# Softmax row totals: from ScalarE's accumulator to TensorE products with a 0/1 matrix, inverted in four pieces

### What does this kernel compute?

```python
# x: 8 sequences of 256 tokens, 256 wide; 16 heads of 16 columns, 4 key groups
q = (x @ Wq.T).reshape(B, S, G, rep, D)
k = (x @ Wk.T).reshape(B, S, G, D)
v = (x @ Wv.T).reshape(B, S, G, D)
scores = jnp.einsum('bqgrd,bkgd->bgrqk', q, k) * scale + bias      # causal, with a distance bias
attn = jax.nn.softmax(scores, axis=-1)
o = jnp.einsum('bgrqk,bkgd->bqgrd', attn, v).reshape(B, S, Hd)
x = _layernorm(x + o @ Wo.T)
# then: sigmoid router, top 6 of 32 experts, expert and shared feed-forward, second layernorm
```

### Which lines change?

The exponentials no longer use the accumulator. `values` runs its products twice, once with v and once with a matrix of zeros and ones in the place of v, so that each row total stands in PSUM sixteen times over, in the layout of the result. VectorE inverts that 128x256 block straight from PSUM in four pieces of 64 columns, each put behind a score unit of its own or in pairs; `norm` then multiplies. The spread copy, its two transposes and the copy from PSUM are gone. For the last half of the last sequence the four pieces and `norm` come one after the other.

```diff
@@ values
-                for kb, pT in ((0, pT0), (1, pT1)):
-                    for odd in range(2):
-                        for g in (2 * pp, 2 * pp + 1):
-                            for r in (odd, 2 + odd):
-                                at, col = 64 * (g % 2) + 32 * (r // 2), HD * (1 - odd)
-                                last = pe.matmul(O_BANK[at:at + 32, P * kb:SEQ], v_sb[par][:, kb, g, col:col + 32],
-                                                 pT[g][:, r, :], start=(kb == 0 and odd == 0),
-                                                 stop=(kb == 1 and odd == 1), skip_group_check=True)
-                last.then_inc(pv_done, 2)
-                pe.wait_ge(l_wide_ready, 2 * b + pp + 1)
-                for qb in range(2):
-                    last = pe.transpose(O_BANK[:, SEQ + P * qb:SEQ + P * qb + P], l_wide[:, qb, :], ident)
-                last.then_inc(l_turned, 1)
+                def over_keys(to, weights):
+                    for kb, pT in ((0, pT0), (1, pT1)):
+                        for odd in range(2):
+                            for g in (2 * pp, 2 * pp + 1):
+                                for r in (odd, 2 + odd):
+                                    at, col = 64 * (g % 2) + 32 * (r // 2), HD * (1 - odd)
+                                    last = pe.matmul(O_BANK[at:at + 32, to + P * kb:to + SEQ],
+                                                     weights(kb, g)[:, col:col + 32], pT[g][:, r, :],
+                                                     start=(kb == 0 and odd == 0), stop=(kb == 1 and odd == 1),
+                                                     skip_group_check=True)
+                    return last
+
+                over_keys(0, lambda kb, g: v_sb[par][:, kb, g, :])
+                over_keys(SEQ, lambda kb, g: ones_w).then_inc(pv_done, 2)
@@ exps
-                                   bias=m_neg[:, u, r:r + 1], scale=-1.0,
-                                   accum_out=row_sum[b_par][:, g // 2, qb, head:head + 1]).then_inc(probs_ready, 1)
+                                   bias=m_neg[:, u, r:r + 1], scale=-1.0).then_inc(probs_ready, 1)
@@ invert, norm
-                dve.reciprocal(l_inv[:], row_sum[par][:, pp].rearrange("p q h -> p (q h)")).then_inc(l_step, 1)
...
-                dve.tensor_copy(l_wide[:].rearrange("p q (h d) -> p (q h) d", d=HD),
-                                l_inv[:].unsqueeze(2).to_broadcast([P, 4 * REP, HD])).then_inc(l_wide_ready, 1)
+                dve.wait_ge(pv_done, 2 * n + 2)
+                need(dve, normed, n)
+                for k in pieces:
+                    at = slice(P // 2 * k, P // 2 * k + P // 2)
+                    dve.reciprocal(l_inv[:, at], O_BANK[:, SEQ:2 * SEQ][:, at]).then_inc(l_inverted, 1)
...
-                dve.tensor_copy(l_rows[:], O_BANK[:, SEQ:2 * SEQ]).then_inc(l_step, 1)
-                dve.wait_ge(l_step, 2 * n + 2)
-                dve.tensor_tensor(attn_T[par][:, pp, :], O_BANK[:, 0:SEQ], l_rows[:], ALU.mult).then_inc(normed, 1)
+                dve.wait_ge(l_inverted, 4 * (n + 1))
+                dve.tensor_tensor(attn_T[par][:, pp, :], O_BANK[:, 0:SEQ], l_inv[:], ALU.mult).then_inc(normed, 1)
@@ VectorE's order, body
                         if (g, u) == (1, 0) and one_behind:
+                            invert(b - 1, 1, (0, 1))
+                        if (g, u) == (1, 1) and one_behind:
+                            invert(b - 1, 1, (2, 3))
                             norm(b - 1, o, 1)
...
-                        if (g, u) == (1, 3):
-                            invert(b, par, 0)
                         if (g, u) == (3, 0):
+                            invert(b, 0, (0, 1))
+                        if (g, u) == (3, 1):
+                            invert(b, 0, (2,))
+                        if (g, u) == (3, 2):
+                            invert(b, 0, (3,))
+                        if (g, u) == (3, 3):
                             norm(b, par, 0)
-                        if (g, u) == (3, 3):
-                            invert(b, par, 1)
@@ behind the loop
             router_piece(b - 1, 0, 0)
+            invert(b, 1, range(4))
             norm(b, 1, 1)
```

More of the change, by code:

```diff
@@ L60 @@
 PACKS_BLANK = V_BLANK + 4
+ONES_SET = PACKS_BLANK + 2
 BIG = 3.0e38
@@ L219, in build @@
         pT1 = [sb(f"pT1_{i}", [P, REP, P], F32, early) for i in range(GROUPS)]
[L220 to L223, removed]
+        ones_w = sb("ones_w", [P, 3 * HD], F32, early)
+        l_inv = sb("l_inv", [P, SEQ], F32, early)
         early.close()
@@ L276, in build @@
         qk_packed = [sem(f"qk_packed{i}") for i in range(2)]
-        l_turned, l_step = sem("l_turned"), sem("l_step")
+        l_inverted = sem("l_inverted")
         scores_ready, biased, probs_ready = sem("scores_ready"), sem("biased"), sem("probs_ready")
         pt_ready, pt_copied, pv_done = sem("pt_ready"), sem("pt_copied"), sem("pv_done")
-        l_wide_ready, normed, wo_done = sem("l_wide_ready"), sem("normed"), sem("wo_done")
+        normed, wo_done = sem("normed"), sem("wo_done")
         ln_step, ln_root, x1_ready = sem("ln_step"), sem("ln_root"), sem("x1_ready")
@@ L566, in values @@
                 need(pe, normed, 2 * b + pp)
-                for kb, pT in ((0, pT0), (1, pT1)):
-                    for odd in range(2):
-                        for g in (2 * pp, 2 * pp + 1):
-                            for r in (odd, 2 + odd):
-                                at, col = 64 * (g % 2) + 32 * (r // 2), HD * (1 - odd)
-                                last = pe.matmul(O_BANK[at:at + 32, P * kb:SEQ], v_sb[par][:, kb, g, col:col + 32],
-                                                 pT[g][:, r, :], start=(kb == 0 and odd == 0),
-                                                 stop=(kb == 1 and odd == 1), skip_group_check=True)
-                last.then_inc(pv_done, 2)
-                pe.wait_ge(l_wide_ready, 2 * b + pp + 1)
-                for qb in range(2):
-                    last = pe.transpose(O_BANK[:, SEQ + P * qb:SEQ + P * qb + P], l_wide[:, qb, :], ident)
-                last.then_inc(l_turned, 1)
+                if isinstance(b, int) and b == 0 and pp == 0:
+                    pe.wait_ge(set_up, ONES_SET)
+                def over_keys(to, weights):
[11 more added lines that the diff above has]
+                over_keys(SEQ, lambda kb, g: ones_w).then_inc(pv_done, 2)
             def project_out(b, par):
@@ L830, in copy_v, with exps @@
                                ).then_inc(v_copied, 1)
-            def exps(b, b_par, g, u):
+            def exps(b, g, u):
                 pair, qb = u // 2, u % 2
@@ L839, in exps @@
                 for r in range(2):
-                    head = REP * (g % 2) + 2 * pair + r
                     act.wait_ge(biased, 2 * unit + r + 1)
                     act.activation(probs[g % 2][qb][:, 2 * pair + r, :], s_neg[u][:, r, 0:n], ACT.Exp,
-                                   bias=m_neg[:, u, r:r + 1], scale=-1.0,
-                                   accum_out=row_sum[b_par][:, g // 2, qb, head:head + 1]).then_inc(probs_ready, 1)
+                                   bias=m_neg[:, u, r:r + 1], scale=-1.0).then_inc(probs_ready, 1)
             def copy_pt(b, g, j):
@@ L882, in body @@
                         if g < GROUPS - 1:
-                            exps(b, par, g + 1, u)
+                            exps(b, g + 1, u)
                         elif ahead:
-                            exps(b + 1, o, 0, u)
+                            exps(b + 1, 0, u)
                         if (g, u) == (at_g, 2) and two_ahead:
@@ L905, in _ @@
             for u in range(4):
-                exps(0, 0, 0, u)
+                exps(0, 0, u)
             split_q(1)
@@ L997, in _ @@
                 dve.memset(k_pack[i][0:P // 2, :, 1, :].bitcast(F32), 0.0).then_inc(set_up, 1)
+            dve.memset(ones_w[:], 0.0).then_inc(set_up, 1)
+            dve.wait_ge(set_up, PACKS_BLANK + 1)
+            dve.memset(ones_w[:, HD:2 * HD], 1.0).then_inc(set_up, 1)
             dve.memset(ones_b[:], 1.0).then_inc(set_up, 1)
@@ L1037, in copy_pt1, with invert @@
                 dve.tensor_copy(pT1[g][:].rearrange("p r t -> p (r t)"), T_BANK[3 * g % 2][:]).then_inc(pt_copied, 1)
-            def invert(b, par, pp):
+            def invert(b, pp, pieces):
                 n = 2 * b + pp
-                dve.wait_ge(probs_ready, 32 * b + 16 * pp + 16)
-                need(dve, l_wide_ready, n)
-                dve.reciprocal(l_inv[:], row_sum[par][:, pp].rearrange("p q h -> p (q h)")).then_inc(l_step, 1)
-                dve.wait_ge(l_step, 2 * n + 1)
-                need(dve, l_turned, n)
-                dve.tensor_copy(l_wide[:].rearrange("p q (h d) -> p (q h) d", d=HD),
-                                l_inv[:].unsqueeze(2).to_broadcast([P, 4 * REP, HD])).then_inc(l_wide_ready, 1)
+                dve.wait_ge(pv_done, 2 * n + 2)
[3 more added lines that the diff above has]
```

(8 more changed lines are left out.)

### Where does the old version spend its time?

The page is one execution under the profiler, slowest core; times in us unless marked ns, Lnnn a source line. Parts: engine busy times, 40 slices in busy tenths (PEclk is TensorE's granted clock), DMA queues, the critical chain, the costliest instruction groups (busy, mean ns, idle before and its releaser), DMA issues.

```text
span 521.4 us, 13073 instructions
## 1 busy us (share of the span) xinstructions
PE 460.5 (88%) x3234; PEld 381.8 (73%) x3235; DVE 367.5 (70%) x1710; ACT 319.3 (61%) x1087; POOL 232.1 (45%) x249
## 2 busy tenths in 40 slices
PE   5968887979797888798889999999999999999983
PEld 3646666757575666544379999999999999998762
DVE  4534769797979898877267777777777777770764
ACT  2877988989888989551025655555555555552034
POOL 4000000536362637477716576666666666573000
PEclk9998998989989988999899999999999999999998
DMA  6386684859596629999759855555555555423994
GB/s 202 122 197 207 134 204 110 225 133 259 168 247 167 188 70 296 290 402 415 289 159 284 251 146 166 153 163 161 154 156 161 164 159 172 123 53 153 420 412 143
DMA packets 62692, 105.30 MB, mean 202 GB/s; under 512 B 9133, under 2 KB 45746, under 8 KB 61496
## 3 DMA queue, kind: packets, MB, share of 16 engines
q1 hardware_dynamic: 47448, 72.00, 47.0%
q0 software_dynamic: 10752, 26.13, 15.3%
q10 hardware_dynamic: 4448, 6.65, 4.2%
HBM read 62.20 MB, written 42.54 MB: 201 GB/s over the span
## 4 chain that ended last, share of the span: by engine, by line
PE 51%; DVE 13%; DMA 11%; POOL 9%; issue 7%; ACT 6%; SPq 1%; POOLq 0%; DVEq 0%; ACTq 0%
PE bank L737 22%; PE bank L746 11%; POOL routed L1454 9%; DVE s_neg L1028 5%; PE bank L727 5%; DMA expert_w<-expert_out 5%; ACT probs L842 4%; PE bank L505 3%; PE bank L572 2%; PE bank L541 2%; DMA k_pack<-k_scratch 2%; PE bank L524 1%; ACT pT L853 1%; DMA k_scratch<-k_lo 1%; PE bank L555 1%
## 5 line engine op out<-in xcount | busy, mean ns | idle before, releaser
L1469 POOL DMA_INDIRECT expert_out<-rows,out_row x128 | 131.5, 1028 | 81.2 <-issue 61.5
L1454 POOL DMA_INDIRECT routed<-rows,position x96 | 93.7, 976 | 155.0 <-DVE position L1192 126.6
L842 ACT ACTIVATE probs<-s_neg,m_neg 128x128 f32<-128x128 f32 (+1 forms) x256 | 114.0, 450 | 17.8 <-DVE m_neg L1028 16.3
L1028 DVE CUSTOM_DVE_ANT_0 s_neg<-bank,bias_sb 128x128 f32<-128x128 f32 (+1 forms) x256 | 79.6, 351 | 27.7 <-PE bank L541 26.3
L945 ACT ACTIVATE eg<-bank 128x128 f32<-128x128 f32 x128 | 35.5, 277 | 83.1 <-PE bank L737 81.7
L746 PE MATMUL bank<-expert_w,ea 128*128 x256 | 78.6, 389 | 2.4 <-issue 1.2
L541 PE MATMUL bank<-k_pack,q_pack 128*128 128x256 f32 x112 | 51.7, 462 | 24.3 <-DVE m_neg L1028 19.6
L737 PEld LDWEIGHTS bank<-x1T,xn 128*128 128x128 f32 x512 | 67.1, 192 | 3.6 <-issue 0.4
L737 PE MATMUL bank<-x1T,xn 128*128 128x128 f32 x512 | 67.6, 275 | 0.2 <-ACT x1T L935 0.2
L952 ACT ACTIVATE rows<-bank,pick 128x256 f32<-128x256 f32 x128 | 60.0, 468 | 2.7 <-DVE out_row L1362 2.4
L853 ACT ACTIVATE pT<-bank 128x512 f32<-128x512 f32 x96 | 55.8, 583 | 3.2 <-PE bank L555 3.2
(11 more groups left out here) (169 smaller groups left out, 800.9 us busy)
## 6 DMA issues: line engine op xcount, KB each, us to landing
xg_all<-routed SPq DMA_DIRECT2D x128, 137.5 KB, 2.2
expert_w<-expert_out SPq DMA_DIRECT2D x16, 768.0 KB, 13.1
expert_w<-expert_weights SPq DMA_DIRECT2D x9, 1024.0 KB, 20.5
q_pack<-q_scratch SPq DMA_DIRECT2D x28, 256.0 KB, 4.3
routed<-empty SPq DMA_DIRECT2D x8, 550.0 KB
k_pack<-k_scratch SPq DMA_DIRECT2D x14, 256.0 KB, 6.3
expert_w<-expert_weights ACTq DMA_DIRECT2D x8, 384.0 KB, 4.3
xt<-xT SPq DMA_DIRECT2D x8, 256.0 KB
```

What stands on the lines that cost most here:

```text
L842: act.activation(probs[g % 2][qb][:, 2 * pair + r, :], s_neg[u][:, r, 0:n], ACT.Exp, bias=m_neg[:, u, r:r + 1], scale=-1.0, accum_out=row_ ...
L1028: dve.tensor_tensor_reduce(out=s_neg[u][:, r, 0:n], in0=SCORES[u][:, n * r:n * r + n], in1=bias_sb[:, REP * g + 2 * pair + r, SEQ - n:SEQ] ...
L1454: pool.indirect_dma_start(routed, bass.IndirectOffsetOnAxis(ap=position[b % ROW_BUFS][:, t, j:j + 1], axis=0), rows[b % ROW_BUFS][:, t, :] ...
L1469: pool.indirect_dma_start(expert_out, bass.IndirectOffsetOnAxis(ap=out_row[:, k:k + 1], axis=0), ey[k], None, bounds_check=TOKENS * TOPK - ...
```

### How long did it take before?

| what | before |
|---|---|
| median of 3 runs | 522.61 us (522.36 to 524.58) |
| the profiled execution's own time | 523.23 us |
| its span in the trace | 521.4 us |
| busy: PE, DVE, ACT | 460.5, 367.5, 319.3 us |
| ACT reads of the accumulator, L842 | x256, mean 194 ns |
| DVE reciprocal of 16 columns, L1044 | mean 247 ns |
| chain of waits, starts of the query projection L505 in two sequences one after the other | 97.48 and 122.82 us |

### What happened to the run time?

The edit cost 2.5% of the run time.

The changed kernel took 537.22 us (median of 4 runs, 533.98 to 539.85) against 522.98 us (522.36 to 524.58, 4 runs) of the kernel before: a ratio of 1.0247, 95% interval 1.0197 to 1.0296. It is 14.2 us slower. Measured again beside the last two experiments it took 538.74 us against 524.66 us, ratio 1.0281 (1.0209 to 1.0352). The profiled execution took 535.11 us, at a span of 533.2 us, 11.8 us longer than before's.

The account below looks back on a forecast made before the run. Three engines were taken as nearly level in attention, so the chain of waits decides. About 1.4 us per sequence over 7 sequences (9.6 us) and 2.9 us at the end, partly hidden, were taken as 8.5 us: 531 us, range 520 to 540.

Parts of the forecast that it names:

- What was taken off the sum: After attention: later work may hide part of the 2.9 us behind the last sequence; 8.5 us taken in all.
- the end of attention: Behind the last sequence: reciprocals stand alone in the chain, 2.2 - 0.42 + 1.07 = 2.9 us more.
- the sum per sequence: Attention, each sequence: 1.5 + 1.07 - 1.2 = about 1.4 us more, over 7 sequences 9.6 us.
- VectorE's part: Attention: reciprocals replacing copies and a small reciprocal add 2.4 us per sequence, of which 1.5 us reach the chain.
- TensorE's part: Attention: value products run twice, 1.44 us less 0.37 us of transposes; 1.07 us counts for second half, first half nothing.
- ScalarE's part: Attention: exponentials without accumulator free 0.2 us for each of 32, 6 us per sequence, of which 1.2 us is won.
- The rival: Attention: ScalarE's 6 us decide, scores come earlier, reciprocals fill VectorE's waits; about 515 us. Faster by over 0.5%: 0.2.

Follow-up runs that it names:

- the last two experiments: Kernel before with VectorE inverting 256 columns from PSUM in four pieces, one set of products, accumulator kept: 541.59 us; and the changed kernel unaltered, run again: 538.74 us.

### Why was the prediction right, and where its sizes were off?

The forecast was 531 us, in a range of 520 to 540, and slower at 0.68. The kernel took 537.22 us: slower, in the range, but 14.2 us above before where 8.5 us had been counted.

**The main cause is the length of VectorE's reciprocals.** Before, the inverses were taken with the queries on the partitions, 16 columns in 246 ns. With the totals made by TensorE in the layout of the result, the same values stand sixteen times over in 256 columns, and four pieces of 530 ns invert them. With the reciprocals replaced by copies of the same columns, all else as in the changed kernel, it took 524.86 us, ratio to before 0.9998. With the long reciprocals put into the kernel before it took 541.59 us, 17 us more than that kernel. That run keeps a copy of 335 ns per half which the change removes, so the change's own part is smaller than 17 us.

**What was taken off the sum: the step that was off most.** The forecast counted 1.4 us per sequence over seven sequences, 9.6 us, and 2.9 us at the end of attention, where the reciprocals stand alone. Of these 12.5 us it took only 8.5, as later work might hide a part. The profiled executions show 9.5 us over the same seven sequences, 1.36 us each, and 2.3 us more from the last value products to the output projection (2.9 to 5.2 us). That projection then starts 11.5 us later (219.48 and 231.01 us), and the span ends 11.8 us later: the work behind attention hid nothing. The medians differ by 14.2 us, since the changed kernel's runs spread: 533.98 and 535.11 us at a mean granted clock of 0.989 and 0.991, 539.32 and 539.85 us at 0.978 and 0.979.

That the sum per sequence came out at the measured 1.36 us is in part luck, as its terms were off in opposite ways.

**VectorE's part: too much work counted, too small a share let through.** The forecast counted 2.4 us more work per sequence and let 1.5 us of it reach the time, since VectorE was thought to hold about half of the chain of waits. The work was added up from the lengths of instructions; the pieces start 0.47 us apart, and VectorE is busy only 1.3 us more per sequence (5.1 us over the third to the sixth, the four that were compared). But nearly all of that arrives: the four sequences are 6.0 us longer, and VectorE's time not busy stays at 14 to 15 us. With copies for the reciprocals VectorE was busy 1.9 us less per sequence, and the 14 us that went are 1.7 us for each of 8 sequences. VectorE's share of the chain was no constant either: in the four sequences it held 43.7 of 100.6 us before and 58.7 of 106.6 us after. It already worked 21.5 of 25.2 us per sequence. In the sequence ahead of the four, where it worked only 17.3 of 23.5 us, 1.5 us more work made the sequence only 0.5 us longer; ScalarE held 9.7 us of the chain there, so its relief may have paid for a part. Its longest waits in the four sequences of the kernel before were for TensorE's results, 9.4 us in all; that a reciprocal, which itself depends on TensorE's products, cannot fill them is argued and not shown.

**TensorE's part: right in size by one run, smaller by the other.** One set of products in two was counted as reaching the time, 1.44 us per sequence, 1.07 us after the transposes that go. The value products run twice in the kernel before cost 11 us, 1.4 us per sequence, with the transposes still there. Taken out of the changed kernel, the second products give back only some 5 us (533.2 us).

**ScalarE's part: wrong in what was freed, and less was won than counted.** The forecast took the longer exponential (397 ns against 277 ns of a plain pass) for a cost of the accumulator and counted 6 us freed per sequence, of which 1.2 us won. The exponential keeps 395 ns without the accumulator. Only the read goes, 0.09 us each, 2.9 us per sequence. Without the accumulator alone the kernel took 517.74 us against 524.32 us, 0.8 us per sequence.

**The rival**, that ScalarE's relief decides and gives 515 us, falls: alone it gives about 7 us, and the changed kernel stands above before by twice that. ScalarE has 1% of the chain of waits in the changed kernel (6% before).

The long reciprocals, the second products and the missing accumulator, each put alone into the kernel before, are +17, +11 and -7 us, together 21 us; the changed kernel stands 14 us above before. It also drops two things that these runs keep: the spread copies, 5.4 us of VectorE's time in all, and the two transposes per half, 0.37 us each time, 5.9 us of TensorE's. What either is worth in the kernel's time was not run alone, so how the 14 us divide is known only roughly. The clock has a part too: with the second products taken out of the changed kernel, TensorE's granted clock is 0.86 to 0.94 in attention and not 1.00, and a query projection takes 3.22 us and not 1.89 us. The forecast did not think of the clock. How much of each part's time is the clock's was not separated.

The Trainium skill, "VectorE: DVE Perf Modes", section "First, the fixed hardware budget", says that VectorE's pipeline runs the reciprocal by an iterative divide in hardware, with a repeat count of 8. The traces do not show the steps, but they agree that it is dearer than a plain pass: 64 columns from PSUM take 530 ns as a reciprocal and 218 ns as a copy.

### What carries over to other kernels?

Before a small reduction is moved to another engine, count the elements per partition that the operations behind it must then handle: 16 columns of a dear operation became 256, and splitting it into pieces did not keep it off the time where the engine was busy 21.5 of 25 us. A loss on the chain should be carried to the end in full unless a row shows what hides it. Where three engines are level, relief of one is worth only its share of the chain (7 us of some 23 us freed), while work added to the one that the others wait for arrives nearly whole. An overlapping instruction's length is no cost; the distance between starts is.

### What did the runs show of the hardware?

- VectorE's reciprocal costs by the column: 16 columns from SBUF 246 ns, 64 columns from PSUM 530 ns (553 ns from SBUF), that is about 6 ns for each further one. Copies from PSUM of 64 and 256 columns take 218 and 423 ns, 1.1 ns for each further one.
- ScalarE's exponential of 128 columns takes 395 ns with no accumulator and 397 ns with one. The read of the accumulator is 194 ns long and costs 0.09 us from start to start.
- Extra TensorE work raised the granted clock. The changed kernel's runs have a mean granted clock of 0.973 to 0.991, and 0.960 to 0.965 with the second products taken out; the kernel before has 0.965 to 0.975, and 0.975 to 0.980 with its value products run twice. The kernel before falls to half speed in three of the four sequences shown; here the two-microsecond stretches around it (length, busy us of the engines, then the clock):

```profile
108.00:110.00 2.00, 1.69 (x12) 1.19 (x10) 1.90 (x13) 1.48 (x8) 1.70 (x3) 1.00 0.69 181
110.00:112.00 2.00, 0.32 (x1) 0.33 (x2) 1.97 (x7) 1.55 (x6) 0.14 (x1) 0.95 0.62 188
112.00:114.00 2.00, 2.00 (x14) 1.37 (x17) 1.90 (x12) 1.64 (x7) 0.00 (x0) 0.50 0.26 82
```

TensorE had stood nearly idle, waiting 1.98 us for VectorE, and was then given 1.2 GHz in place of 2.4. In the changed kernel's profile the clock is 1.00 in every sequence from 76 to 205 us; a like wait of 1.48 us there was not followed by a fall. The Trainium skill, "TensorE: Matmul & The Clock Gate", section "What's actually happening", says that a gate passes half or all of the pulses by how busy the array has lately been. The rows agree as to the two levels and the idling ahead of the fall.
